# Masked attention scores on VectorE, and an earlier hand-over from attention to the gated MLP

### What is the reference?

```python
# second layer: 16 heads of 32, masked keys get no weight
scores = jnp.einsum('bhsd,bhtd->bhst', q, k) * scale
scores = jnp.where(mask[None, None, :, :], -jnp.inf, scores)
attn = jax.nn.softmax(scores, axis=-1)
out = jnp.einsum('bhst,bhtd->bhsd', attn, v)
...
# third layer: attention on a normed x, then a gated MLP on a normed x
x = x + _attention(_tc_rmsnorm(x, t, g1w, g1b, b1w, b1b), Wq, Wk, Wv, Wo)
return x + _swiglu(_tc_rmsnorm(x, t, g2w, g2b, b2w, b2b), gate_w, hid_w, out_w)
```

### What does the change do?

- In the second layer VectorE adds the mask and takes the maximum of a head in one operation (four per unit), and writes the sums into the tile that ScalarE reads (a masked key now has -2**100, not -1e30). The four mask matmuls and the identity in half precision are gone. The maximum is not subtracted: it is scaled into a bias of its own for each head, and the exponential is made head by head with that bias.
- Two more groups of x are loaded, normed with the MLP's gains and split in the last attention groups, into tiles that the MLP then reads as its first x. The first gate and up weights are loaded and split in the last attention group, into the tiles that held attention's weights. The MLP's own beginning is left out. A spare staging tile is dropped, and x's split tiles are the same as the MLP's.
- In groups with a norm, ScalarE makes an exponential of one element per partition in slot 10, after the square roots. In the second layer it reads the output of the group before after the first exponentials, not ahead of the second.

The diff, cut to its core:

```diff
@@ -39,7 +39,7 @@
 SCALE = float(HD) ** -0.5
 LIFT = 14 * float(np.log(2.0))
 FIELD = 0.3 * 0.7
-MASKED = -1e30
+MASKED = -2.0 ** 100
 TURNED = 4


@@ -429,11 +428,13 @@
         turned, turn_begun = [sem(f"turned{n}") for n in range(TURNED)], sem("turn_begun")
         load_begun, end_begun = sem("load_begun"), sem("end_begun")
         piece_loaded, piece_high, piece_low, piece_stored = (sem("piece_" + n) for n in ("loaded", "high", "low", "stored"))
+        first_loaded, first_high, first_low = [sem("first_loaded0"), sem("first_loaded1")], sem("first_high"), sem("first_low")
         new_weights = {at: sem("new_w" + at[0] + str(at[1])) for at in PIECES}
...
         s_full, top_ready, shift_done, exp_done = sem("s_full"), sem("top_ready"), sem("shift_done"), sem("exp_done")
+        mask_begun = sem("mask_begun")
         p_high, p_low = sem("p_high"), sem("p_low")
         pv_done, rz_step, o_free = sem("pv_done"), sem("rz_step"), sem("o_free")
@@ -452,11 +453,18 @@
         def has(i, ahead):
             return not isinstance(i, int) or i + ahead < ALL

+        def has_x(i, ahead):
+            return has(i, ahead - 2)
+
+        def beyond(n):
+
+            return isinstance(n, int) and n >= ALL
+
         def post(i):
             return has(i, 0) and not (isinstance(i, int) and i < 1) and lay(i - 1) == 1

         def pre(i):
-            return has(i, 2) and lay(i + 2) == 2
+            return has_x(i, 2) and lay(i + 2) == 2

         def paired(i):

@@ -564,6 +572,11 @@
         def operand(n):
             return xf[:] if lay(n) == 2 else xin[:]

+        def operands(n):
+            if isinstance(n, int) and n > ALL:
+                return hh[:, :, T:2 * T], hl[:, :, T:2 * T]
+            return xh, xl
+
         def residual(n):

             return spare[1][:].rearrange("p (c t) -> p c t", c=CH) if isinstance(n, int) and n == 2 * G - 1 else xres[:]
@@ -759,20 +779,16 @@
                 c, b = divmod(u, NB)
                 m = c // 2
                 n = UNITS * i + u
-                masked = lay(i) == 1
                 if positive(n):
                     pe.wait_ge(shift_done, n)
                 if u % 4 == 0:
                     pe.wait_ge(a_free[0], a_done(i, ("k", m)))
                     pe.wait_ge(a_free[1], a_done(i, ("q", m)))
-                if masked:
-                    for h in range(4):
-                        nc.tensor.matmul(bank_s[:, h, :], k["ident_b"][:], k["mask"][:], start=True, stop=False)
                 at = slice(b * P, (b + 1) * P)
                 for step, (q_t, k_t) in enumerate(((qh, kh), (qh, kl), (ql, kh))):
                     for h in range(4):
                         rows = slice(HD * h, HD * (h + 1))
-                        mm = nc.tensor.matmul(bank_s[:, h, :], q_t[rows, c, at], k_t[rows, c, at], start=step == 0 and not masked, stop=step == 2)
+                        mm = nc.tensor.matmul(bank_s[:, h, :], q_t[rows, c, at], k_t[rows, c, at], start=step == 0, stop=step == 2)
                 mm.then_inc(s_full, 1)

             def weigh_values(i, u):
@@ -939,6 +952,12 @@
             def exponentials(i, u):
                 n = UNITS * i + u
                 act.wait_ge(shift_done, n + 1)
+                if lay(i) == 1:
+                    act.wait_ge(top_ready, UNITS * i + u + 1)
+                    for h in range(4):
+                        last = nc.scalar.activation(shifted[:, u % 2, h], shifted[:, u % 2, h], ACT.Exp, bias=exp_bias[:, u % 2, h:h + 1], scale=SCALE)
+                    last.then_inc(exp_done, 1)
+                    return
                 nc.scalar.activation(shifted[:, u % 2], shifted[:, u % 2], ACT.Exp, bias=k["lift"][:, 0:1], scale=SCALE).then_inc(exp_done, 1)

             def high_output(g, m):
@@ -974,14 +993,21 @@
                 act.wait_ge(v_rest, NB * p + b + 1)
                 nc.scalar.activation(v2[:, b, :, 0:HD], vr[:, b].rearrange("p (h d) -> p h d", h=H), ACT.Copy).then_inc(v_second, 1)

+            def first_weights_high():
+
+                for m, (kind, n) in enumerate((("k", ("k", 1)), ("v", ("v", 1)))):
+                    act.wait_ge(a_full[m], a_done(ALL - 1, n))
+                    act.wait_ge(first_loaded[m], 16)
+                    nc.scalar.activation(flat3(wh[kind][:, 0:2]), spare[m][:], ACT.Copy).then_inc(first_high, 1)
@@ -1002,7 +1028,7 @@
             def body(i):
                 pieces = pieces_of(i)
                 for s in range(SLOTS):
-                    if s == 1 and positive(i):
+                    if s == 1 and positive(i) and lay(i) != 1:
                         high_output(i - 1, 1)
                     if s == 10:
                         high_output(i, 0)
@@ -1014,10 +1040,15 @@
                     if len(norms(i)) == 2 and s == 8:
                         act.wait_ge(eps_set, 1)
                         nc.scalar.activation(root[:], eps[:], ACT.Sqrt)
-                    if s == 3 and has(i, 1):
+                    if norms(i) and s == 10:
+                        act.wait_ge(eps_set, 1)
+                        nc.scalar.activation(root[:], eps[:], ACT.Exp)
+                    if s == 3 and has_x(i, 1):
                         high_x(i + 1)
                     if s < UNITS:
                         exponentials(i, s)
+                    if s == 0 and lay(i) == 1:
+                        high_output(i - 1, 1)
                     if s == 0:
                         for b in range(NB):
                             first_values(i, b)
@@ -1038,9 +1069,12 @@
                         deviations(i)
                     if s == 8 and piece_of(i) is not None:
                         high_piece(piece_of(i))
+                    if s == 9 and isinstance(i, int) and i == ALL - 1:
+                        first_weights_high()

             iterate(act, body)
             high_output(ALL - 1, 1)
+            high_x(ALL + 1)

         @block.vector
         def _(dve):
@@ -1086,8 +1120,24 @@
                     last = nc.vector.tensor_tensor(low[:, 2 * m:2 * m + 2, :], src, f32(high[:, 2 * m:2 * m + 2, :]), ALU.subtract)
                 last.then_inc(a_free[bk], 1)

+            def mask_scores(i, u):
+
+                n = UNITS * i + u
+                dve.wait_ge(s_full, n + 1)
+                dve.wait_ge(p_low, n - 1)
+                dve.sem_inc(mask_begun, 1)
+                for h in range(4):
+                    last = nc.vector.tensor_tensor_reduce(out=shifted[:, u % 2, h], in0=bank_s[:, h], in1=k["mask"][:], scale=1.0, scalar=-3e38,
+                                                          op0=ALU.add, op1=ALU.max, accum_out=top[:, u % 2, h:h + 1])
+                last.then_inc(shift_done, 1)
+                dve.wait_ge(shift_done, n + 1)
+                nc.vector.tensor_scalar(exp_bias[:, u % 2, :], top[:, u % 2, :], -SCALE, LIFT, ALU.mult, ALU.add).then_inc(top_ready, 1)
+
             def shift_scores(i, u):
                 n = UNITS * i + u
+                if lay(i) == 1:
+                    mask_scores(i, u)
+                    return
                 dve.wait_ge(s_full, n + 1)
                 nc.vector.reduce_max(top[:, u % 2, :], bank_s, AX_X).then_inc(top_ready, 1)
                 dve.wait_ge(top_ready, n + 1)
@@ -1145,9 +1195,10 @@

                 if positive(local(n)):
                     dve.wait_ge((y_ready, x_normed)[kind], local(n))
-                gains, biases = ((k["gain"], k["shift"]), (k["g1"], k["b1"]))[kind]
-                nc.vector.tensor_copy(gt[kind][:], gains[:, :, bass.ds(NB * local(n), NB)])
-                nc.vector.tensor_copy(bt[kind][:], biases[:, :, bass.ds(NB * local(n), NB)])
+                gains, biases = ((k["gain"], k["shift"]), (k["g2"], k["b2"]) if beyond(n) else (k["g1"], k["b1"]))[kind]
+                at = bass.ds(NB * (n - ALL if beyond(n) else local(n)), NB)
+                nc.vector.tensor_copy(gt[kind][:], gains[:, :, at])
+                nc.vector.tensor_copy(bt[kind][:], biases[:, :, at])

             def norm_start(i, kind, n):

@@ -1269,6 +1320,9 @@

             iterate(dve, body)
             low_output(ALL - 1, 1)
+            for m, kind in enumerate("kv"):
+                dve.wait_ge(first_high, m + 1)
+                nc.vector.tensor_tensor(flat3(wl[kind][:, 0:2]), spare[m][:], f32(flat3(wh[kind][:, 0:2])), ALU.subtract).then_inc(first_low, 1)
             for m in range(2):
                 read_fill(ALL - 1, ("o", m))

@@ -1316,7 +1371,7 @@
                     rest_of_values(i, b)
                 for b in range(NB):
                     third_values(i, b)
-                if has(i, 1) and lay(i + 1) != 1:
+                if has_x(i, 1) and lay(i + 1) != 1:
                     low_x(i + 1)
                 if post(i):
                     shift_residual(i - 1)
@@ -1326,9 +1381,10 @@
                     norm_end(i + 2)

             iterate(pool, body)
-
-
-def gated_mlp(nc, hold, k, x_in, layer_in, partial, x_out, w_gate, w_hid, w_out):
+            low_x(ALL + 1)
+
+
```

(124 more changed lines are left out.)

35 lines of the change are left out of this document (15 added, 20 removed).

### Where does the old version spend its time?

One profiled execution on the slowest core, in us unless ns is written; L12 is line 12 of the kernel. 1 busy time (PEld: TensorE's weight loads), 2 busy tenths in 40 slices (PEclk: granted clock), 3 DMA queues, 4 the chain that ended last, 5 costly groups with the idle time before them and its releaser, 6 DMA issues. The chain is left out here.

```text
span 3035.6 us, 69785 instructions
## 1 busy us (share of the span) xinstructions
PE 2907.8 (96%) x27253; PEld 2524.4 (83%) x27253; DVE 2051.9 (68%) x3656; ACT 1363.4 (45%) x2222; POOL 655.8 (22%) x546
## 2 busy tenths in 40 slices
PE   5999999999899999998999999599999999999997
PEld 4899999998788999887888888488888888888886
DVE  5788778886688888887777777554444454655554
ACT  2555545554466666655566665322222232222221
POOL 0222222221121111132223332122222221111111
PEclk7999999999999999999999999699999999999999
DMA  3444444448444444574433344411111140111101
GB/s 137 90 127 123 131 125 124 128 116 193 128 100 102 109 100 102 128 178 119 111 104 111 100 108 99 159 56 56 56 63 62 65 157 29 42 56 42 55 28 42
DMA packets 515354, 300.45 MB, mean 99 GB/s; under 512 B 411776, under 2 KB 485632, under 8 KB 514720
## 3 DMA queue, kind: packets, MB, share of 16 engines
q1 hardware_dynamic: 515232, 298.76, 36.5%
HBM read 139.31 MB, written 58.72 MB: 65 GB/s over the span
## 5 line engine op out<-in xcount | busy, mean ns | idle before, releaser
L942 ACT ACTIVATE att_shifted<-att_shifted,keep_lift 128x512 f32<-128x512 f32 x384 | 276.1, 719 | 328.4 <-DVE att_shifted L1096 324.6
L1092 DVE TENSOR_REDUCE att_top<-att_bank_s 128x4 f32<-128x512 f32 x384 | 263.9, 687 | 203.6 <-PE att_bank_s L775 200.1
L1688 DVE TENSOR_TENSOR mlp_act_t<-mlp_bank_u,mlp_sg 128x512 f32<-128x512 f32 x128 | 88.4, 690 | 454.0 <-ACT mlp_sg L1590 450.4
L1730 POOL TENSOR_TENSOR mlp_al<-mlp_act_t,mlp_ah 128x512 fp32r<-128x512 f32 x128 | 174.7, 1365 | 857.0 <-ACT mlp_ah L1596 857.0
L1590 ACT ACTIVATE mlp_sg<-mlp_bank_g 128x512 f32<-128x512 f32 x128 | 76.5, 598 | 628.0 <-PE mlp_bank_u L1503 627.9
L937 ACT ACTIVATE att_pq<-att_shifted 128x512 f16<-128x512 f32 x384 | 240.7, 627 | 188.2 <-DMA att_pt<-att_pq 181.8
L1100 DVE TENSOR_TENSOR att_pq<-att_shifted,att_pq 128x512 f16<-128x512 f32 x384 | 266.9, 695 | 26.7 <-ACT att_pq L937 26.5
L1096 DVE TENSOR_TENSOR att_shifted<-att_bank_s,att_top 128x512 f32<-128x512 f32 x384 | 265.4, 691 | 16.3
L790 PEld LDWEIGHTS att_bank_o<-keep_v,att_pt 128*128 128x128 f16 x7680 | 213.1, 96 | 51.7 <-issue 15.6
L790 PE MATMUL att_bank_o<-keep_v,att_pt 128*128 128x34 bf16 x7680 | 237.8, 178 | 15.3 <-DMA att_pt<-att_pq 11.4
L726 PE MATMUL att_bank_a<-att_oth,att_woh 128*128 128x256 f32 x768 | 234.7, 306 | 1.5 <-DVE att_otl L1136 1.5
(11 more groups left out here) (254 smaller groups left out, 8121.4 us busy)
## 6 DMA issues: line engine op xcount, KB each, us to landing
resid<-att_xres SPq DMA_DIRECT2D x47, 512.0 KB, 2.8
mlp_xf<-resid SPq DMA_DIRECT2D x32, 512.0 KB, 5.0
mlp_res<-resid SPq DMA_DIRECT2D x32, 512.0 KB, 4.6
att_xin<-resid SPq DMA_DIRECT2D x31, 512.0 KB, 3.6
att_xres<-resid SPq DMA_DIRECT2D x31, 512.0 KB, 4.3
att_xin<-in_x SPq DMA_DIRECT2D x16, 512.0 KB, 4.5
att_xres<-in_x SPq DMA_DIRECT2D x16, 512.0 KB, 3.8
att_spare<-in_w_next SPq DMA_DIRECT2D x16, 512.0 KB, 3.9
```

The source lines that it names most:

```text
L942: nc.scalar.activation(shifted[:, u % 2], shifted[:, u % 2], ACT.Exp, bias=k["lift"][:, 0:1], scale=SCALE).then_inc(exp_done, 1)
L1092: nc.vector.reduce_max(top[:, u % 2, :], bank_s, AX_X).then_inc(top_ready, 1)
L1730: nc.gpsimd.tensor_tensor(al[:, c % 2, :], act_t[:, c % 2, :], f32(ah[:, c % 2, :]), ALU.subtract).then_inc(a_low, 1)
```

### How long did it take before?

| | us |
|---|---|
| median of three runs | 3041.84 (3039.84 to 3043.53) |
| the profiled execution | 3037.38 |
| its span | 3035.6 |
| TensorE busy in the span | 2907.8 (96%) |
| VectorE busy | 2051.9 (68%) |
| ScalarE busy | 1363.4 (45%) |
| GpSimd busy | 655.8 (22%) |

### What was predicted before the run?

The prediction took TensorE to set the time in the masked layer, busy 554.50 of 570 us. From 3042 us it took 25 for the mask and 20 for the MLP's start, giving about 2997 us, range 2972 to 3024.

### Did it help?

The kernel now needs 1.6% less time.

The kernel takes 2991.61 us (median of four runs, 2989.96 to 2993.71) against 3041.26 us; the ratio is 0.9836, with a 95% interval from 0.9819 to 0.9853. That is 50 us less. The profiled execution has a span of 2988.9 us against 3035.6.

What follows compares the result with a forecast made beforehand.

Steps and rivals of the forecast that it cites:

- 25 us for the mask: Masked second layer: removing the mask matmuls frees 42 us of TensorE, of which 25 were counted as gain.
- 20 us for the start of the MLP: Hand-over from attention to MLP: with x and first weights ready most idle time goes; 20 us counted.
- a stretch in which TensorE was busy 6.12 of 30 us: Hand-over from attention to MLP, at a clock of 0.61; most of this was to go.
- I count only 25 of the 42 us: Masked layer: gain cut because VectorE's and ScalarE's shares rise, both on a chain in fixed order.
- The 42 us: Masked layer: four mask matmuls take 0.33 us of TensorE per unit, 42 us for 128 units.
- even in busy time: VectorE per masked unit: new operations estimated at 1.2 to 1.5 us against 1.38 before, about even.
- some 5 us more per group: ScalarE, masked layer: 720 ns exponential becomes four short ones, 1.1 to 1.4 us, some 5 us more per group.
- nearly 90% and about 75%: Masked layer: VectorE's share rises from 81% to nearly 90%, ScalarE's from 61% to about 75%.
- they would mostly keep up: Masked layer: work leaving TensorE should shorten the layer as long as VectorE and ScalarE keep up.
- a tiny one: VectorE per masked unit: a tiny operation beside four of 128x128, within the estimated 1.2 to 1.5 us.
- The rival that did not come: Masked layer: joined operations over 0.6 us each make VectorE set the pace, near 3060 us; slower had chance 0.09.

### Why was the prediction right, and which of its terms were not?

The forecast was 2997 us, faster, from 25 us for the mask and 20 us for the start of the MLP; 2991.6 was measured. The MLP's term was right in kind and near in size, the mask's was not there, and that the sum came out is luck: 25 us counted too many stood against 17 us that were not counted, 4.5 more at the MLP and a rest.

- **The main cause.** The kernel is 50 us faster because TensorE no longer stands still at three seams: where the second and the third layer begin, and where the MLP begins. With the MLP's start put back alone the kernel took 3016.07 us against 2991.61, so x and weights made ready inside attention are worth 24.5 us; the forecast had 20, from a stretch in which TensorE was busy 6.12 of 30 us. With the wait for the new output weights, and the place of their loads, put back alone it took 3008.4 us, so 17 us lie there.
- **The term that was left out.** The forecast did not speak of that wait, though the whole diff moves it: from the end of a layer's first group to the one projection that reads the weights. The trace before had it, 6.4 and 8.8 us of TensorE behind one load, and groups of 47.5 and 49.0 us that became 38.0 and 37.4. The loss was larger than the waits, because the granted clock stood at 0.50 for 6.8 and 10.2 us behind them.
- **The step that failed: "I count only 25 of the 42 us" for the mask.** With the mask put back on TensorE alone the kernel took 2991.79 us against 2991.61, and a masked group takes 35.86 us against 35.72. As the change stands, moving the mask was worth nothing beyond the 1.3 us to which these times compare.
- **The 42 us were too many.** They were 0.33 us per unit, read from the first mask matmul to the first of the scores, or 2.6 us per group. In a run without the bias operation and with one exponential per unit (it leaves out the maximum, so it is for timing alone) TensorE is busy 299.38 of 300 us and a regular group takes 33.81 us, 2.04 less than before. Per unit the matmuls around the scores move together by 0.22 to 0.29 us, not 0.33. That run took 2964.54 us, 27.3 less than with the mask put back: what the forecast hoped for was there, but not to be had with the work that took the mask's place.
- **What ate those 2.04 us.** VectorE's work was foreseen rightly as even in busy time (248.85 us before and 248.58 after, of 300), and ScalarE's as some 5 us more per group (350.12 to 419.24 us over about 16 groups, some 4.4 each). The shares were forecast at nearly 90% and about 75%, and came to 82% and 74%. That both still had idle time was taken to mean that they would mostly keep up. They did not, because both work in a fixed order between TensorE's scores and its next ones: TensorE waited 13.2 us for VectorE at the scores from 800 to 1300 us, where before it had no such wait. The bias operation, "a tiny one" in the forecast, waits in three of eight units until a GpSimd operation ends, up to 1.21 us instead of 0.17 in a regular group. Without it a group takes about 34.45 us, and with a reduction of the same shape in its place, which never waits (156 to 160 ns), 34.66. So 1.06 us are that wait and about 0.21 us the operation. With it gone, making one exponential instead of four gives back another 0.64 us. Only 0.13 us is left as gain: 0.13 + 1.06 + 0.21 + 0.64 = 2.04.
- **The Trainium skill**, "SBUF — State Buffer", section "Who interferes with whom", says that VectorE's tensor_scalar can take the port pair that it shares with GpSimd, that the later of the two blocks until the first is done, and that tensor_reduce on this chip does not contend. The trace agrees: all 45 bias operations of over 0.2 us began after a GpSimd operation and ended within 0.03 us behind it, and the reduction kept to 160 ns.
- **The rival that did not come.** Slower would have needed over 0.6 us for each joined add and maximum on PSUM. They take 0.286 us and start 0.21 us apart.
- **Left open.** Taken out one at a time, the parts make about 41 of 48 to 50 us. About 1.5 us of the difference are in the masked layer's first group, where the wait and the mask matmuls cost more together than apart; the rest was not isolated. The exponential of one element that ScalarE now makes in slot 10 was in every run and was not tested alone. The start of the kernel alone moves by up to 4 us between traces (92.0 to 96.2 us to the first group in kernels that hardly differ up to there).

### What carries over to other kernels?

Read every moved wait in a diff as a term of its own, and look for it in the waits before: here one load at each of two layers' seams was worth 17 us, and the 512 mask matmuls in the loop nothing. Work taken from a full engine pays only as far as the next chain in fixed order allows, so price what the change puts into that chain, the small operation and the split one above all, and not the free share of its engines. Read what an operation costs a full engine from the distance between its neighbours with it and without it, not from its own start to the next. On VectorE, a small operation between two SBUF tiles can wait for a whole GpSimd operation; here a form that does not wait gave back 1.06 of the 1.27 us per group that the bias operation cost.

### What did the runs show of the hardware?

- VectorE's joined add and maximum of 128x128 from PSUM, with the sums written out, takes 276 to 293 ns with an accumulator read of 83 ns behind it; four start 0.21 us apart.
- A tensor_scalar of 128x4 took between 169 and 1565 ns, by what GpSimd was doing; a reduction of the same shape 156 to 160 ns.
- Four exponentials of 128x128 take 1.27 us on ScalarE where one of 128x512 takes 0.72.
- TensorE's granted clock stood at 0.50 for 6.8 and 10.2 us after TensorE had waited 6.4 and 8.8 us for the output weights, and at 1.00 over the same seams when it did not wait.
